# Depthwise convolution on four quarters of TensorE in full fp32, and weight splitting moved from GpSimd to VectorE

**Profiler page.** One profiled execution on the slowest core, in us unless ns is written; L12 is line 12 of the kernel. 1 busy time (PEld: TensorE's weight loads), 2 busy tenths in 40 slices (PEclk: granted clock), 3 DMA queues, 4 the chain that ended last, 5 costly groups with the idle time before them and its releaser, 6 DMA issues.

```text
span 946.3 us, 15646 instructions
## 1 busy us (share of the span) xinstructions
PE 799.9 (85%) x4866; PEld 634.9 (67%) x4866; DVE 604.2 (64%) x1348; ACT 588.8 (62%) x1023; POOL 477.1 (50%) x560
## 2 busy tenths in 40 slices
PE   3898999999999999999943956999884079999990
PEld 1575677676776776777723945787763079999990
DVE  2765577677766787866615267899765155666661
ACT  2886788888897887888823023666441066767760
POOL 2854687457476466540431023456554325666651
PEclk9999999999999999999975556999985589999996
DMA  9696679969899699652540082112412257888835
GB/s 236 194 317 154 129 222 293 303 183 270 288 247 293 196 267 295 217 154 54 120 93 7 1 363 120 30 35 40 34 26 37 74 178 183 217 206 214 219 51 170
DMA packets 80061, 159.26 MB, mean 168 GB/s; under 512 B 27787, under 2 KB 57673, under 8 KB 73889
## 3 DMA queue, kind: packets, MB, share of 16 engines
q0 software_dynamic: 29024, 77.72, 32.8%
q1 hardware_dynamic: 50981, 80.85, 28.7%
HBM read 124.95 MB, written 35.48 MB: 170 GB/s over the span
## 4 chain that ended last, share of the span: by engine, by line
PE 55%; DMA 10%; issue 9%; POOL 9%; ACT 6%; DVE 5%; SPq 3%; another core or an unknown queue 1%; POOLq 0%; ACTq 0%; DVEq 0%
PE ps L475 12%; PE ps L503 8%; PE ps L479 6%; POOL od L1195 4%; PE ps L580 4%; DMA od<-yo,xs 3%; POOL xs L1187 3%; PE ps L460 2%; PE ps L613 2%; PE ps L492 2%; PE ps L461 2%; PE ps L462 2%; DMA ld<-own,posu 2%; PE ps L489 2%; PE ps L490 2%
## 5 line engine op out<-in xcount | busy, mean ns | idle before, releaser
L1263 DVE TENSOR_TENSOR Al<-A,Ah 120x512 fp32r<-120x512 f32 x98 | 88.9, 907 | 72.0 <-ACT A L784 69.6
L784 ACT ACTIVATE Ah<-ps,pk 120x512 fp32r<-120x512 f32 x98 | 76.4, 780 | 36.6 <-PE ps L462 31.1
L1274 DVE SCALAR_TENSOR_TENSOR Ct<-ps,wr,A 96x512 f32<-96x512 f32 x98 | 73.0, 744 | 39.7 <-PE ps L492 39.0
L503 PE MATMUL ps<-Dt,pk 96*96 96x256 f32 x392 | 93.0, 380 | 1.7 <-ACT Dt L799 1.6
L1195 POOL DMA_INDIRECT od<-yo,xs x40 | 64.1, 1602 | 59.0 <-DVE yo L1594 51.7
L1257 DVE TENSOR_TENSOR xl<-xin,xh 108x512 fp32r<-108x512 f32 x98 | 78.6, 803 | 19.8 <-DMA xh<-in_xh 17.1
L475 PE MATMUL ps<-Ah,wh 120*96 120x512 f32 x294 | 85.5, 400 | 0.0
L475 PE MATMUL ps<-Ah,wl 120*96 120x512 f32 x294 | 85.2, 399 | 0.0
L479 PE MATMUL ps<-Al,wh 120*96 120x512 f32 x294 | 85.0, 398 | 0.0
L1268 DVE TENSOR_TENSOR Bl<-Bt,Bh 96x512 fp32r<-96x512 f32 x98 | 81.2, 829 | 2.8
L1032 POOL DMA_DIRECT2D xh<-in_xh x49 | 28.0, 572 | 105.9 <-PE ps L462 93.2
(11 more groups left out here) (236 smaller groups left out, 2099.1 us busy)
## 6 DMA issues: line engine op xcount, KB each, us to landing
w1r<-w1d SPq DMA_DIRECT2D x20, 1155.0 KB, 6.0
xin<-in_xh SPq DMA_DIRECT2D x49, 432.0 KB
xh<-in_xh POOLq DMA_DIRECT2D x49, 432.0 KB, 6.2
w1d<-w1o POOLq DMA_DIRECT2D x8, 1155.0 KB, 5.8
w2d<-w2o POOLq DMA_DIRECT2D x8, 1152.0 KB, 6.7
w2r<-w2d SPq DMA_DIRECT2D x8, 1152.0 KB, 15.3
wr<-in_wreg SPq DMA_DIRECT2D x49, 181.9 KB, 6.4
w1f<-in_ew POOLq DMA_DIRECT2D x8, 768.0 KB, 5.1
```

Of the source, the lines that this page charges most:

```text
L503: last = mm(ps[0:96, 5 + gy % 2, 0:256], pkc("w1", MI, dy * 96, dy * 96 + 96), Dt[:, DBUF[gy], :, dy:RS:4, :], start=(dy == 0), stop=(dy = ...
L784: last = fn(o, ps[0:MA, k % 2, 0:N].rearrange("p (b r) -> p r b", b=B), ACT.Gelu, scale=pkc("v", MA, 2 * half, 2 * half + 1), bias=pkc("v" ...
L1263: ve.tensor_tensor(Al[:, k % 2, 1:1 + RS, :], A[:, k % G], Ah[:, k % 2, 1:1 + RS, :].bitcast(F32), ALU.subtract).then_inc(s_Al, 1)
L1274: ve.scalar_tensor_tensor(Ct[:, k % 2, :].rearrange("p (r b) -> p r b", b=B), ps[0:MI, 4, 0:N].rearrange("p (r b) -> p r b", b=B), wr[0:MI ...
```

**Timings so far.**

| | before |
|---|---|
| time, median of 3 | 952.37 us (950.14 to 954.32) |
| profiled execution: time, span | 947.86 us, 946.3 us |
| mean granted TensorE clock | 0.899 of full speed |
| TensorE busy | 799.9 us (85%) |
| VectorE, ScalarE, GpSimd busy | 604.2, 588.8, 477.1 us |
| end of the tower's last conv3 (timeline) | about 487.5 us |
| TensorE busy in 120 to 320 us | 199.43 of 200 us |
| DMA engines' busy share, 120 to 320 us | 0.91, 264 GB/s |

**Task.**

```python
G = 7     # 7 x 7 regions of 16 x 16 pixels, each with weights of its own
def region_layer_dw(x, wdw, sdw, bdw, wpw, spw, bpw):
    B, C, H, W = x.shape
    h, w = (H // G, W // G)
    xr = x.reshape(B, C, G, h, G, w).transpose(0, 2, 4, 1, 3, 5).reshape(B, G * G * C, h, w)
    y = gelu(bn(conv(xr, wdw, 1, 1, groups=G * G * C), sdw, bdw))
    y = bn(conv(y, wpw, 1, 0, groups=G * G), spw, bpw)
    xr = y + xr
    return xr.reshape(B, G, G, C, h, w).transpose(0, 3, 1, 4, 2, 5).reshape(B, C, H, W)
x = gelu(bn(conv(x, w0, 1, 1), s0, b0))                 # 3 -> 12 channels, 3x3
x = region_layer_dw(x, wdw, sdw, bdw, wpw, spw, bpw)    # depthwise 3x3, pointwise 12 -> 12
x = gelu(x)
x = gelu(bn(conv(x, w1, 4, 0), s1, b1))                 # 4x4, stride 4
x = gelu(bn(conv(x, w2, 2, 0), s2, b2))
x = bn(conv(x, w3, 2, 0), s3, b3)
```

**Modification.**

- The conv0 output gets a new layout: channels in two groups of 60 partitions, at partition 0 and at 64 (48 of the half and 12 of the halo each). conv0's weights, scales and biases are laid out to match, and small transfers fill the gaps.
- The depthwise of both halves of a region is issued together: 12 full fp32 matmuls of 60 rows x 48 columns, over four quarters of the array (row half by column half), and no rounded copy of the conv0 output and no low part of it are made. For the odd half the two groups leave swapped; the pointwise has a second, swapped copy of its weights (`ws`) that puts them back.
- TensorE, ScalarE and VectorE go by regions in place of half regions. TensorE: conv0 of the next region, conv1 of the last, pointwise of this one, depthwise of the next.
- Only the pointwise weights are still split, by VectorE; it also makes the low parts of the expert weights. GpSimd issues transfers.
- TensorE's and VectorE's loops over the regions are unrolled.

```diff
 NTOK = B * TOK
-LEAD = 3
+LEAD = 2
+CG, GI, GA = 64, MI // 2, MA // 2
+MR, MO = 128, CG + GI
 
...
-            w0h, w0l = early("w0h", [KX, MA], F32R), early("w0l", [KX, MA], F32R)
-            wr = early("wr", [MA, G, WR])
-            wh, wl = early("wh", [MA, G, 4 * MI], F32R), early("wl", [MA, G, 4 * MI], F32R)
-            A = early("A", [MA, G, RS, B])
-            Ah, Al = early("Ah", [MA, 2, RS + 2, B], F32R), early("Al", [MA, 2, RS + 2, B], F32R)
-            Bt = early("Bt", [MI, 2, N])
-            Bh, Bl = early("Bh", [MI, 2, N], F32R), early("Bl", [MI, 2, N], F32R)
-            Ct = early("Ct", [MI, 2, N])
-            Dt = early("Dt", [MI, 3, 2, RS, B])
+            w0h, w0l = early("w0h", [KX, MR], F32R), early("w0l", [KX, MR], F32R)
+            v0 = early("v0", [MR, 4])
+            wr = early("wr", [MR, G, WR])
+            ws = early("ws", [MO, G, MI + 4])
+            wh, wl = early("wh", [MO, G, 2, CG], F32R), early("wl", [MO, G, 2, CG], F32R)
+            wsh, wsl = early("wsh", [MO, G, 2, CG], F32R), early("wsl", [MO, G, 2, CG], F32R)
+            A = early("A", [MR, G, RS + 2, B])
+            Bt = early("Bt", [MO, 2, N])
+            Bh, Bl = early("Bh", [MO, 2, N], F32R), early("Bl", [MO, 2, N], F32R)
+            Ct = early("Ct", [MO, 2, N])
+            Dt = early("Dt", [MO, 3, 2, RS, B])
+            w1p = early("w1p", [MO, 4 * 96])
             Et = early("Et", [96, G, 2, B, 4])
             Ft = early("Ft", [112, G, 2 * B])
...
+                w = wreg[bass.ds(r, 1)].rearrange("o p n -> (o p) n")
+                for g in range(2):
+                    i = slice(g * GI, (g + 1) * GI)
+                    sp.dma_start(wr[g * CG:g * CG + GI, gy], w[i]).then_inc(s_w[gy], 16)
+                    sp.dma_start(wr[g * CG + GI:g * CG + GA, gy], w[MI:MA].rearrange("(s g c) n -> g s c n", s=2, g=2)[g]).then_inc(s_w[gy], 16)
+                    sp.dma_start(ws[(1 - g) * CG:(1 - g) * CG + GI, gy], w[i, 3 * MI:]).then_inc(s_w[gy], 16)
 
             def store_tokens(it):
...
             def depthwise(k, it):
+
+
                 t = it * NT + k
                 gy = k % NT // 2
-                if k % 2 == 0:
-                    pe.wait_ge(s_ws, it * G + k // 2 + 1)
-                pe.wait_ge(s_A, t + 1)
+                pe.wait_ge(s_ws, it * G + k // 2 + 1)
+                pe.wait_ge(s_A, t + 2)
                 if k >= 2:
-                    pe.wait_ge(s_B, t - 1)
-                o = ps[0:MI, 2 + k % 2, 0:N]
-                for w in (wh, wl):
-                    for dy in range(3):
-                        mm(o, w[:, gy, dy * MI:(dy + 1) * MI], Ah[:, k % 2, dy:dy + RS, :],
-                           start=(w is wh and dy == 0), stop=False)
-                pe.wait_ge(s_Al, t + 1)
+                    pe.wait_ge(s_B, t)
                 for dy in range(3):
-                    last = mm(o, wh[:, gy, dy * MI:(dy + 1) * MI], Al[:, k % 2, dy:dy + RS, :], start=False, stop=(dy == 2))
-                last.then_inc(s_dw, 1)
+                    for m, g in ((0, 0), (0, 1), (1, 0), (1, 1)):
+                        c = (g if m == 0 else 1 - g) * CG
+                        last = mm(ps[c:c + GI, 2 + m, 0:N], wr[g * CG:g * CG + GA, gy, dy * MI + g * GI:dy * MI + (g + 1) * GI],
+                                  A[g * CG:g * CG + GA, (k + m) % G, dy:dy + RS, :], start=(dy == 0), stop=(dy == 2))
+                        if dy == 2 and g == 1:
+                            last.then_inc(s_dw, 1)
 
             def pointwise(k, it):
                 t = it * NT + k
                 gy = k % NT // 2
                 pe.wait_ge(s_B, t + 1)
-                if k >= 1:
-                    pe.wait_ge(s_C, t)
-                o = ps[0:MI, 4, 0:N]
-                mm(o, wh[0:MI, gy, 3 * MI:4 * MI], Bh[:, k % 2, :], start=True, stop=False)
-                mm(o, wl[0:MI, gy, 3 * MI:4 * MI], Bh[:, k % 2, :], start=False, stop=False)
+                if k >= 2:
+                    pe.wait_ge(s_C, t - 1)
+                o = ps[:, 4 + k % 2, 0:N]
+                hi, lo = ((wsh, wsl) if k % 2 else (wh, wl))
+                hi, lo = (w[:, gy].rearrange("p g n -> p (g n)") for w in (hi, lo))
+                mm(o, hi, Bh[:, k % 2, :], start=True, stop=False)
+                mm(o, lo, Bh[:, k % 2, :], start=False, stop=False)
                 pe.wait_ge(s_Bl, t + 1)
-                mm(o, wh[0:MI, gy, 3 * MI:4 * MI], Bl[:, k % 2, :], start=False, stop=True).then_inc(s_pw, 1)
-
-            def conv1(k, it):
-
-                t = it * NT + k
-                gy = k % NT // 2
-                pe.wait_ge(s_D, t + 1)
-                if k >= 4:
-
-                    pe.wait_ge(s_E, it * G + k // 2 - (1 if gy else 0))
+                mm(o, hi, Bl[:, k % 2, :], start=False, stop=True).then_inc(s_pw, 1)
+
+            def conv1(gy, it):
+
+                r = it * G + gy
+                pe.wait_ge(s_D, 2 * r + 2)
+                if r >= 1:
+                    pe.wait_ge(s_E, r)
                 for dy in range(4):
-                    last = mm(ps[0:96, 5 + gy % 2, 0:256], pkc("w1", MI, dy * 96, dy * 96 + 96),
+                    last = mm(ps[0:96, 6, 0:256], w1p[:, dy * 96:dy * 96 + 96],
                               Dt[:, DBUF[gy], :, dy:RS:4, :], start=(dy == 0), stop=(dy == 3))
                 last.then_inc(s_conv1, 1)
...
-            pe.wait_ge(s_init, 1)
-            pe.wait_ge(s_w0s, 2)
+            pe.wait_ge(s_w0s, 4)
             conv0(0, 0)
 
             pe.wait_ge(s_const, 16 * 5)
             mm(ps[0:16, 7, 0:TOK], qkc("f", 0, 16, 3), qkc("f", 16, 16 + TOK, 3), start=True, stop=True).then_inc(s_fpe, 1)
             conv0(1, 0)
-            depthwise(0, 0)
             pe.wait_ge(s_fact, 1)
             mm(ps[0:16, 7, 64:64 + TOK], qkc("f", 66, 82, 16), fa[:, 5, :], start=True, stop=True).then_inc(s_fpe, 1)
-            conv0(2, 0)
+            pe.wait_ge(s_gap, 16 * 5)
+            pe.wait_ge(s_pz, 1)
+            depthwise(0, 0)
             pe.wait_ge(s_fact, 2)
             for h in range(2):
                 last = mm(ps[0:DC, 7, 128 + 64 * h:128 + 64 * h + TOK], qkc("w3", h * DC, h * DC + DC, 16), fa[:, 4, :],
                           start=True, stop=True)
             last.then_inc(s_fpe, 1)
-            depthwise(1, 0)
-            pointwise(0, 0)
-
-            def slot(k, it, more=4):
-
-                if more > 3:
+
+            def region(r):
+
+                it, k = r // G, r % G * 2
+                if r + 1 < G * G:
+                    conv0(k + 2, it)
                     conv0(k + 3, it)
-                if more > 2:
+                if r >= 1:
+                    conv1((r - 1) % G, (r - 1) // G)
+                if r % G == 1 and r > G:
+                    conv3(it - 1)
+                pointwise(k, it)
+                pointwise(k + 1, it)
+                if r + 1 < G * G:
                     depthwise(k + 2, it)
-                if more > 1:
-                    pointwise(k + 1, it)
-                if k % 2:
-                    conv1(k, it)
-                if k == NT:
-                    conv2(it)
-                if k == NT + 1:
-                    conv3(it)
-
-            for k in range(LEAD):
-                slot(k, 0)
-            with pe.Fori(0, G - 1) as it:
-                for k in range(LEAD, NT + LEAD):
-                    slot(k, it)
-            for k in range(LEAD, NT):
-                slot(k, G - 1, NT - k)
+                if r % G == 0 and r:
+                    conv2(it - 1)
+
+            for r in range(G * G):
+                region(r)
+            conv1(G - 1, G - 1)
             conv2(G - 1)
             conv3(G - 1)
...
             def gelu_conv0(k, it):
-                half = k % 2
-                act.wait_ge(s_conv0, it * NT + k + 1)
-
-                for o in (Ah[:, k % 2, 1:1 + RS, :], A[:, k % G]):
-                    last = fn(o, ps[0:MA, k % 2, 0:N].rearrange("p (b r) -> p r b", b=B), ACT.Gelu,
-                              scale=pkc("v", MA, 2 * half, 2 * half + 1), bias=pkc("v", MA, 2 * half + 1, 2 * half + 2))
-                last.then_inc(s_A, 1)
+                half, t = k % 2, it * NT + k
+                act.wait_ge(s_conv0, t + 1)
+                fn(A[:, k % G, 1:1 + RS, :], ps[0:MR, k % 2, 0:N].rearrange("p (b r) -> p r b", b=B), ACT.Gelu,
+                   scale=v0[:, 2 * half:2 * half + 1], bias=v0[:, 2 * half + 1:2 * half + 2]).then_inc(s_A, 1)
 
             def gelu_dw(k, it):
                 gy = k % NT // 2
                 act.wait_ge(s_dw, it * NT + k + 1)
+                sc = ws[:, gy, MI:] if k % 2 else wr[0:MO, gy, 4 * MI:]
                 for o in (Bh, Bt):
-                    last = fn(o[:, k % 2, :], ps[0:MI, 2 + k % 2, 0:N], ACT.Gelu, scale=wr[0:MI, gy, 4 * MI:4 * MI + 1],
-                              bias=wr[0:MI, gy, 4 * MI + 1:4 * MI + 2])
+                    last = fn(o[:, k % 2, :], ps[0:MO, 2 + k % 2, 0:N], ACT.Gelu, scale=sc[:, 0:1], bias=sc[:, 1:2])
```

(230 more changed lines are left out.)

6 lines of the change are left out of this document (removed).

**After the run.** The kernel now needs 9.4% more time.

The changed kernel takes 1037.34 us (median of 4 runs, 1032.0 to 1045.11), the kernel before 951.25 us in the same runs: a ratio of 1.0941, 95% interval 1.0874 to 1.1008. It is slower by 9.4%, where 930 us had been forecast. Every ratio here compares fast runs only; of the ten runs of one experiment (e2, low parts back on GpSimd) four were in a slower state, about 1% longer, and its fast ones have a median of 929.62 us.

The account below looks back on a forecast made before the run. The bound was the chain of depthwise, six GELUs and signalling, 7.9 us, plus 0.5 us for conv3's wait: 8.4 us a region against 9.06. Gaining 26 us, less about 5 us at the start, it predicted 930 us, range 900 to 965.

Parts of the forecast that it names:

- VectorE's new work fits in its idle time: Tower stage: VectorE, busy 44.52 of 60.00 us, can take the added work; no cost was set for it.
- The rival with the right number: Tower depthwise: only column halves overlap, so 5.4 us, a region about 10.9, kernel about 1040; chance of slower 0.18.
- The depthwise on four quarters: Tower region: 24 fp32 passes, 10.8 us in a row, take 2.7 us with four tiles at once.
- the changing over: Tower depthwise: 0.2 us added to the 2.7 us of the overlapped passes, giving 2.9 us.
- The time of a region: Tower: 8.4 us a region instead of 9.06, over about 40 undisturbed regions.
- the ring: Tower region: depthwise 2.9 us, six GELUs 4.7 us and some 0.3 us of signalling, 7.9 us in all.
- TensorE's own work: Tower region: 9.06 us less 4.1 us of rounded products plus 2.9 us of new depthwise, 7.8 us.
- The wait of conv3 for conv2's GELU: Tower, once in seven regions, before the pointwise: about 3.5 us more, 0.5 us a region.
- The start: Kernel start: first depthwise waits for more loads and for VectorE, about 5 us lost.
- 26 us gained in the regions: Tower: 8.4 us a region instead of 9.06 over about 40 undisturbed regions gains 26 us.

Follow-up runs that it names:

- e2: The changed kernel with the low parts of the expert weights made by GpSimd again, all else as changed: 931.64 us, ratio 0.9832.

**Why the prediction was wrong.**

**The main cause: a new wait in GpSimd's queue.** The change makes the low parts of the expert weights on VectorE and leaves their stores to GpSimd, which issues its transfers in order. So each store waits for VectorE (95.4 + 91.4 us of GpSimd's time between 180 and 480 us, 12 stores), and behind the store, in the same queue, stands the transfer of the rounded input three regions ahead. It is issued at the end of one region of VectorE and VectorE asks for it at the start of the next, but it needs 7.4 us to land. About once in two regions VectorE stood up to 7.7 us for it (81.4 us in that stretch), and TensorE, behind VectorE, up to 6.7 us (70.5 us); the tower went from 9.2 to 11.8 us a region. With VectorE's low parts made two regions earlier, one constant, the kernel took 928.23 us in place of 1037.34 us. With them back on GpSimd it took 931.64 us, and with VectorE's program untouched and only GpSimd's stores two regions later 926.54 us. Three edits that have little in common but that wait return the same 106 to 111 us: beside the kernel before, which took 943.57 to 946.24 us in their runs and 951.25 us in the first, a loss of 9.4% became a gain of 1.7 to 2.1%. The new layout and the unrolled loops stand in all three, so they are not the loss. The Trainium skill's page "DMA: Bandwidth & Descriptors", in its section "Anatomy of one DMA", states that a semaphore wait happens on the issuing sequencer before dispatch; the trace agrees, with 15.53 us in which GpSimd stood before a store and the transfer of the rounded input issued 0.55 us after it.

**The step that failed** was "VectorE's new work fits in its idle time", and with it the wait between the two engines, which stood in the sum at nothing. The work does fit: VectorE was busy for 26.96 of 60 us in the slow kernel and for 32.93 of 60 us with its low parts made earlier, against 44.52 us before. But busy time was the wrong question for work that was moved from one engine to another. Before, GpSimd made the low parts and stored them itself, 0.30 us after the last of them:

```profile
304.86 0.60 POOL L1017 DMA_DIRECT2D w1d<-w1o  x1 [0.30 <-POOL w1o L1014]
```

After the move it has to wait for another engine's place in another order, and the prediction gave no price to what stands behind that wait. The landing time of the rounded input (6.2 us on the page of before) and the order of GpSimd's program were both at hand.

**The rival with the right number had the wrong mechanism.** The prediction's way to the other side was that quarters of the array that differ in rows do not overlap, with a depthwise of 5.4 us and a kernel of about 1040 us; 1037.34 us were measured. That the numbers agree is chance. Depthwises of 5.3 us even stand in the trace, but one such ran at a granted clock of 0.50, after a gap of TensorE, and the next at 1.00 in 2.79 us. With 24 more products in the gap the one behind it took 2.79 us too. A time that agrees with a rival does not show the rival's mechanism.

**The depthwise on four quarters was right.** 2.9 us with the changing over were forecast, 2.79 us measured, for 24 passes that would take about 10.8 us in a row by the prediction's estimate (24 x 0.45 us). The Trainium skill's page "TensorEngine Tiling (Array Packing)", under "Key Properties", has tiles work independently, weight loads and products alike; the trace agrees for row and column halves together, by the factor of 3.9 (10.8 / 2.79).

**The time of a region was right, but its limit was not the ring.** The ring is the chain from one depthwise through six GELUs to the next. The prediction put it at 7.9 us and TensorE's own work at 7.8 us, with the share of conv2 and conv3, and took the ring as the limit. In the undisturbed region from 531.65 to 539.06 us the ring is through after 6.95 us (its last GELU ends at 538.60 us), since its six GELUs take 4.1 us (534.48 to 538.60) and not 4.7, and TensorE is busy for all of the 7.41 us. So TensorE's work was still the limit there. With the low parts made earlier, conv2 takes 1.7 us and conv3 1.3 us of TensorE once in seven regions (408.70 to 410.42 and 415.81 to 417.09 us); with this share, 0.4 us, the work is 7.8 us, as forecast. The wait of conv3 for conv2's GELU, put at 3.5 us, is there: TensorE stands 2.0 us. The best row of seven takes 57.3 us (351.38 to 408.70), 8.2 us a region, where 8.4 had been forecast.

**The start was mis-signed and small.** 5 us were set against the change for its later first depthwise; the first conv2 came 4.1 us earlier than before.

**What the wait had hidden.** Without the wait the kernel took 926.54 to 931.64 us, near the forecast of 930 us, but this is in part luck: the forecast had 26 us gained in the regions and 5 us lost at the start. With the stores later or the low parts earlier 35 regions take 308.4 to 310.3 us, 10 to 12 us less than before, and the start gains 4 to 6 us. With the low parts on GpSimd they take 316.8 us, only 4 us less. That is 8.8 to 9.1 us a region and not 8.2, and VectorE still stands 20.4 and 21.8 us for the rounded input between 180 and 420 us in the first two. The DMA engines' share from 240 to 300 us is 0.97 with the stores later, 1.08 with the low parts earlier, at 281 GB/s in both, and the rounded input lands after a median of 9.3 and 9.4 us, against 6.2 us before. That the transfers are what now holds the tower is argued from these figures; the kernel before moved the same 281 GB/s with TensorE always busy, and no run took the question by itself. What can be said is that leaving out the region weights' transfers in the kernel with the wait returned only about 1.3 of the 9.4 points.

**The clock is a second term, and its size stays open.** Behind a gap of some 6 us TensorE's granted clock was at about 0.50 and not at 1.00, 1.2 and 2.4 GHz, and the next depthwise took 1.2 to 2.6 us longer, 14 times in 35 regions, 29 us in all. The Trainium skill's page "TensorE: Matmul & The Clock Gate", in its Part 1 on the clock gate, has the clock set by how busy the array has been recently, between these two levels; the windows at 0.50 and 1.00 agree. Filling the gaps with products brought the clock from 240 to 300 us from 0.86 to 0.97, but the kernel only to 1023.39 us, since the products ran 0.8 us past the data and the wait itself was still there.

**What to carry to other kernels.**

When arithmetic is moved off an engine that also issues transfers, the semaphore that joins the two is the cost to look for: list what stands behind that wait in the issuing queue, and compare the distance from the wait to the next use, in time, with the landing time of what stands there. Here it was less than a region against 7.4 us. With the store two regions later the kernel took 926.54 us, with the store one region later still 1008.79 us, because the queue had a second wait (5.63 us for its own store's landing) between. Idle time of the engine that takes the work does not tell this.

Small matmuls of 60 x 48 in full fp32 on four quarters of the array can cost less than the rounded products they replace: 2.79 us against 18 x 0.23 = 4.1 us for a region, with no low part to be made.

**What the runs showed of the hardware beyond that.**

- Four 60-row, 48-column tiles, two by rows and two by columns, run at once even though the two passes of each matmul follow one another in the program: 24 passes over 512 columns in 2.79 us, 0.116 us each, with the granted clock at 1.00.
- The granted clock was at 0.50 right behind a gap of about 6 us, through the 5.3 us of the depthwise (309.60 to 314.90 us), and at 1.00 from there to 319.60 us, TensorE being busy all the time; the next depthwise took 2.79 us again.
- GpSimd's transfers of 432 KB landed after a median of 6.2 us in the kernel before, 7.6 us in the changed one, and 9.3 and 9.4 us in the kernels with the stores two regions later and with the low parts two regions earlier, which moved 281 GB/s from 240 to 300 us (the changed kernel 165).
